# One GpSimd instruction of six tiles in place of two of three: the product by B in a selective scan on eight cores

## The chip, the cores and the metric

The kernel runs as one program on all 8 cores of a Trainium2 chip, the same instructions on each core. Cores 0 to 3 lie on one die and hold the first image of the batch, cores 4 to 7 lie on the other and hold the second. The metric is the device time in microseconds of the slowest core. Before the change the median of 3 runs is 2799.85 us.

## What is computed

Two layers are applied to two images of 96 channels and 96 x 96 pixels. The change touches the first layer's selective scan. A projection and a depthwise convolution give 192 channels, which are laid out in four directions, so 768 channels of 9216 tokens. Each channel has 16 states. Cut to what matters:

```python
def step(h, inps):
    u_t, dt, B_t, C_t = inps
    dA = jnp.exp(dt[:, :, None] * A)
    h = dA * h + (dt * u_t)[:, :, None] * B_t[:, None, :]
    y = jnp.einsum('bdn,bn->bd', h, C_t) + Dv * u_t
    return (h, y)
```

After the scan come a layer norm, a gate and a projection, and then the second layer with scans of another kind and a merge of four directions.

## The kernel before, in words

All four engines and the queues are written out by hand: each engine has its own list of instructions, and semaphores tie them.

The 768 channels are KT = 6 tiles of 128 partitions, the 9216 tokens are NCH = 18 chunks of T = 512. The scan goes through the chunks, and in each chunk through the N = 16 states, so there are 288 turns, numbered g. One turn handles all six tiles of one state over one chunk:

- ScalarE makes the decays, exp(dt * A), six instructions of one tile (`decay`, line 1036), into a pair of PSUM banks that alternate.
- GpSimd makes the product (dt * u) * B, two instructions of three tiles each (`state`, line 821), into a ring of DBU_RING = 3 turns. B of a pair of states is spread over the partitions by a DMA that SyncE issues (`spread_b`, line 661).
- VectorE runs six scans of one tile (`scan`, line 1363). The scan of tile k of turn g waits for its decay and for its product; the semaphore `dBu_ready` counts two a turn, one for each half of three tiles, and line 1358 waits for 2 * g + k // HALF + 1.
- TensorE turns the scanned tiles (line 1738), ScalarE scales them by C (line 1046), and TensorE adds them up.

Beside this, the next chunk's dt and dt * u are prepared: VectorE finishes a softplus (`finish_softplus`, line 1351) in steps 1, 4, 6, 8, 10 and 12 of a chunk, behind the fourth scan of the state, and GpSimd makes dt * u by two tiles (`times_u`, line 800) in steps 5, 9 and 13. Both are left out in the last chunk.

GpSimd's order is set by the loop over `STEPS` at lines 825 to 831. At step s it first, when s is even, copies the last columns of states s - 2 and s - 1 into `carry` for the next chunk (`keep_carry`, line 807), then makes the product of state s + 1, and then, in the three steps named, dt * u. The copy waits for all six scans of state s - 1:

```python
pool.wait_ge(scanned, KT * (g + 1))
pool.tensor_copy(carry[:, n - 1:n + 1, :], last).then_inc(carry_kept, 2)
```

A line of instructions on an engine is worked off in order, so the products of the two next states stand behind that copy. SyncE's `spread_b` for pair p waits until the products of pair p - 2 are made, and `times_u` waits until all products of the chunk before the present one are made.

Of the kernel before, what the change touches and what calls it, by code (L numbers as in the profile page):

```python
# [30 lines left out]
ALU = mybir.AluOpType  # L31
# [23 lines left out]
T = 512  # L55
TB = T // 128
NCH = L // T
KT = 4 * D // 128
PAIRS = KT // 2
HALF = KT // 2  # L60
# [27 lines left out]
H_RING, DBU_RING = 3, 3  # L88
# [26 lines left out]
def vmamba_then_s6(nc, x, win, wdw, wdv, v192, wxp, alog, dp, wdel, wout, w1, b1, yw, yb, wt, bm, ow, ob, const, inner,  # L115
                   pick, out):
    ctx = ExitStack()
    with ctx:
# [3 lines left out]
        def sem(name):  # L122
            return ctx.enter_context(nc.semaphore(name))
# [61 lines left out]
        def lay(at, sizes):  # L185
            out_ = []
            for n in sizes:
                out_.append(arena[:, at:at + n])
                at += n
            assert at <= ARENA, at  # L190
            return out_

        def part_at(name, at, shape):
# [36 lines left out]
        uu, ab, ee, ww, ll, uu_odd, dbu, h, ys, xd, f_out = lay(at_first_u, [  # L230
            4 * T, 2 * T, 2 * T, 2 * T, 2 * T, 4 * T, DBU_RING * KT * T, H_RING * KT * T, PAIRS * T, T, 2 * LAT])
        dt, du = (v.rearrange("p (q k t) -> p q k t", q=2, k=KT) for v in (dt, du))
        dbu = dbu.rearrange("p (q k t) -> p q k t", q=DBU_RING, k=KT)
        h = h.rearrange("p (q k t) -> p q k t", q=H_RING, k=KT)
        bb = bb.rearrange("p (q i t) -> p q i t", q=2, i=2)
# [135 lines left out]
        du_ready = sem("du_ready")  # L371

        B_spread = [sem(f"B_spread_{q}") for q in range(2)]
        dBu_ready = sem("dBu_ready")
        decay_ready = sem("decay_ready")
        scanned = sem("scanned")
# [77 lines left out]
        def wait(eng, semaphore, count):  # L454

            if count > 0:
                eng.wait_ge(semaphore, count)
# [323 lines left out]
        def _(pool):  # L781
# [28 lines left out]
            def state(g):  # L810
                c, n = divmod(g, N)
                pair = g // 2
                if n % 2 == 0:
                    pool.wait_ge(B_spread[pair % 2], 16 * (pair // 2 + 1))
                b = bb[:, pair % 2, n % 2, :].unsqueeze(1).broadcast_to([128, HALF, T])
                for half in range(2):
                    ks = slice(half * HALF, (half + 1) * HALF)
                    pool.wait_ge(du_ready, KT * c + (half + 1) * HALF)

                    wait(pool, scanned, KT * (g - DBU_RING) + (half + 1) * HALF)  # L820
                    pool.tensor_tensor(dbu[:, g % DBU_RING, ks, :], du[:, c % 2, ks, :], b, ALU.mult).then_inc(dBu_ready, 1)  # L821

            for pair in range(PAIRS):
                times_u(0, pair)
            for step in STEPS:
                if is_state(step - 1) and step % 2 == 0:
                    keep_carry(step - 1)
                if is_state(step + 1):
                    state(step + 1)
                if (made := piece(step, DU_AT)) and made[1] % 2:  # L830
                    times_u(made[0], made[1] // 2)
# [1189 lines left out]
```

## Time and profile before

| | us |
|---|---|
| median of 3 runs | 2799.85 (2799.17 to 2806.45) |
| profiled execution, its time | 2827.21 |
| its span on the slowest core, core 4 | 2825.4 |
| its span on the fastest core, core 0 | 2784.0 |
| first to last scan of the first layer, core 4 | 188.4 to 2299.8 |

In the profile an engine's busy time is the union of its instructions' records. The records of neighbouring instructions of one engine overlap a little, so the cost of one instruction in a row of many is read from start to start. A row of the timeline may merge several instructions of one kind: its first number is the start of the first, its second the time to the end of the last.

### The profile page before, as it was taken

Reading aid. Unit: us, or ns where it says so; the run is one execution under the profiler, and the core shown is the slowest. Engines: PE = TensorE matmul, PEld = TensorE weight load, DVE = VectorE, ACT = ScalarE, POOL = GpSimd, SP = SyncE. Lnnn points to the kernel's source line nnn. Section 1 sums busy time; section 2 is a strip of 40 time slices with the busy share of each in tenths; the row PEclk is TensorE's granted clock in tenths of the full one; section 3 lists DMA queues with packets and bytes.
Section 4 is the critical chain, followed back from the end, with each engine's and each line's share of the span. In section 5 each row is a group of like instructions: output and inputs, shape, how many; then the busy total and the mean of one; then the engine's idle time right before and its main releaser. Section 6 shows DMA issues by size and latency. Waiting matters only on the chain.

```text
span 2825.4 us, 43412 instructions; the slowest of 8 cores (2784.0 to 2825.4 us)
## 1 busy us (share of the span) xinstructions
PE 2337.7 (83%) x13662; PEld 1718.1 (61%) x13662; DVE 2579.4 (91%) x2455; ACT 2332.5 (83%) x3899; POOL 2293.5 (81%) x909
## 2 busy tenths in 40 slices
PE   5888788888888888888888888888998667897599
PEld 2746566666666666666666666666676554554498
DVE  5979999999999999999999999999999975699843
ACT  3359999999999999999999999999898875377621
POOL 2359999999999999999999999999999953432310
PEclk9999999999999999999999999999889997776588
DMA  3421112111111111111112111121111433346730
GB/s 92 137 91 50 57 50 64 36 60 57 50 64 43 53 57 50 64 53 60 62 50 75 53 61 55 48 72 50 61 53 39 138 108 107 102 166 218 233 96 9
DMA packets 71882, 215.09 MB, mean 76 GB/s; under 512 B 11548, under 2 KB 16550, under 8 KB 70855
## 3 DMA queue, kind: packets, MB, share of 16 engines
q1 hardware_dynamic: 67300, 198.86, 21.4%
q0 software_dynamic: 3392, 12.98, 1.5%
q8 instruction: 113, 1.85, 0.3%
q14 instruction: 113, 0.93, 0.1%
q10 hardware_dynamic: 964, 0.47, 0.1%
HBM read 136.35 MB, written 75.92 MB: 75 GB/s over the span
## 4 chain that ended last, share of the span: by engine, by line
PE 20%; ACT 18%; DVE 12%; issue 11%; POOL 7%; DMA 1%; DVEq 0%; ACTq 0%; POOLq 0%
ACT banks L1036 7%; PE banks L1738 7%; DVE arena L1363 6%; POOL arena L821 6%; ACT arena L1046 5%; PE banks L1912 4%; PE banks L1733 3%; PE banks L1875 3%; DVE arena L1457 2%; DVE arena L1351 1%; ACT arena L1022 1%; ACT arena L986 1%; DMA h_d<-arena 1%; PE banks L1896 1%; POOL arena L800 1%
## 5 line engine op out<-in xcount | busy, mean ns | idle before, releaser
L1363 DVE TENSOR_TENSOR_SCAN arena<-banks,carry,arena 128x512 f32<-128x512 f32 x1728 | 2047.3, 1258 | 14.7 <-POOL arena L821 6.0
L821 POOL TENSOR_TENSOR arena<-arena 128x1536 f32<-128x1536 f32 x576 | 1967.1, 3443 | 0.2 <-issue 0.2
L1738 PE MATMUL banks<-cst,arena 128*128 128x128 f32 x10584 | 1365.9, 278 | 357.6 <-DVE arena L1363 163.1
L1738 PEld LDWEIGHTS banks<-cst,arena 128*128 128x128 f32 x10584 | 1187.6, 142 | 777.5 <-DVE arena L1363 560.2
L1036 ACT ACTIVATE banks<-arena,aneg 128x512 f32<-128x512 f32 x1728 | 1195.8, 692 | 108.7 <-DVE arena L1363 105.4
L1046 ACT ACTIVATE arena<-banks,cct 128x384 f32<-128x384 f32 x1152 | 650.5, 565 | 16.0 <-PE banks L1738 15.2
L1733 PE MATMUL banks<-arena,cst 128*128 128x512 f32 x612 | 320.1, 606 | 0.7 <-ACT arena L986 0.7
L800 POOL TENSOR_TENSOR arena<-arena 128x1024 f32<-128x1024 f32 x54 | 127.4, 2360 | 28.1 <-DVE arena L1325 28.1
L1457 DVE TENSOR_TENSOR_SCAN arena<-arena 128x768 f32<-128x768 f32 x66 | 117.9, 1811 | 5.1 <-DMA h_d<-arena 1.8
L1875 PE MATMUL banks<-arena 96*128 96x384 f32 x288 | 119.0, 580 | 0.5 <-DVE arena L1437 0.4
L1912 PE MATMUL banks<-y_hi,w 128*128 128x384 f32 x384 | 113.2, 372 | 0.0
L1647 PE MATMUL banks<-arena,wdl 97*128 97x512 f32 x216 | 111.9, 602 | 0.6 <-ACT cct L982 0.3
L1217 ACT CAST y_hi<-arena 128x384 fp32r<-128x384 f32 x48 | 24.6, 513 | 98.4 <-DVE arena L1513 88.2
L1861 PE MATMUL banks<-arena,cst 128*128 128x480 f32 (+1 forms) x192 | 78.3, 570 | 32.8 <-DVE arena L1457 32.8
L1287 DVE SCALAR_TENSOR_TENSOR arena<-arena,taps 128x2304 f32<-128x2304 f32 x32 | 97.3, 3078 | 0.6
L1733 PEld LDWEIGHTS banks<-arena,cst 128*128 128x128 f32 x612 | 94.4, 195 | 2.6 <-ACT arena L986 1.5
L842 POOL TENSOR_TENSOR arena<-arena 128x512 f32<-128x512 f32 (+1 forms) x36 | 35.1, 996 | 74.9 <-ACT arena L1143 74.9
L1875 PEld LDWEIGHTS banks<-arena 96*128 96x128 f32 x288 | 65.8, 230 | 48.8 <-issue 44.0
L878 POOL TENSOR_TENSOR arena<-arena 128x384 f32<-128x384 f32 x24 | 32.3, 1346 | 67.9 <-ACT arena L1165 67.9
L1513 DVE SCALAR_TENSOR_TENSOR arena<-banks,b1s,arena 128x384 f32<-128x384 f32 x48 | 29.1, 614 | 61.5 <-PE banks L1896 59.3
L1861 PEld LDWEIGHTS banks<-arena,cst 128*128 128x128 f32 x192 | 43.0, 289 | 69.3 <-issue 58.3
L1179 ACT COPY arena<-arena 128x1536 f32<-128x1536 f32 x24 | 68.2, 2840 | 16.0 <-DVE arena L1457 16.0
(169 smaller groups left out, 1911.6 us busy)
## 6 DMA issues: line engine op xcount, KB each, us to landing
arena<-bc_d SPq DMA_DIRECT2D x144, 512.0 KB, 3.7
h_d<-arena SPq DMA_DIRECT2D x96, 384.0 KB, 2.4
y_d<-arena SPq DMA_DIRECT2D x17, 768.0 KB, 6.0
arena<-y_d SPq DMA_DIRECT2D x17, 768.0 KB, 5.9
arena<-u_d SPq DMA_DIRECT2D x36, 256.0 KB, 3.7
z_d<-arena SPq DMA_DIRECT2D x27, 256.0 KB, 2.3
arena<-z_d SPq DMA_DIRECT2D x9, 768.0 KB, 4.9
u_d<-arena SPq DMA_DIRECT2D x4, 1152.0 KB, 5.9
```

The source lines that it names most:

```text
L800: pool.tensor_tensor(du[:, m % 2, ks, :], dt[:, m % 2, ks, :], u_of(m, pair), ALU.mult).then_inc(du_ready, 2)
L821: pool.tensor_tensor(dbu[:, g % DBU_RING, ks, :], du[:, c % 2, ks, :], b, ALU.mult).then_inc(dBu_ready, 1)
L1036: act.activation(DA[k % 2][:, :], dt[:, c % 2, k, :], ACT.Exp, scale=aneg[:, n * KT + k:n * KT + k + 1]) \
L1046: act.activation(sc[:, use % SC_RING, :], P[b % 2][:, 0:UC], ACT.Copy, scale=cct[:, c % 3, b, n:n + 1]) \
L1363: dve.tensor_tensor_scan(h[:, g % H_RING, k, :], DA[k % 2][:, :], dbu[:, g % DBU_RING, k, :], carry[:, n, k:k + 1], ALU.mult, ALU.add).the ...
L1457: dve.tensor_tensor_scan(l_h[:, n % HRING, :], a, v, start, ALU.mult, ALU.add).then_inc(l1_scanned, 1)
L1647: pe.matmul(delta_bank(m, i)[:, :], wdl[:, i * 128:(i + 1) * 128], xd[0:97, :], start=True, stop=True) \
L1733: pe.matmul(delta_bank(m, i)[:, :], ident, part[:, i % 2, :], start=False, stop=True, skip_group_check=True) \
L1738: return pe.matmul(to, of, ident, start=first, stop=True, is_transpose=True, skip_group_check=True)
L1861: mm = pe.matmul(to[:, at:at + n_], ident, of, start=True, stop=True)
L1875: pe.matmul(bank[i % 2 * 3 + j][:, 0:R4], l_w[:, w * 128:(w + 1) * 128], xr[:, r * R4:(r + 1) * R4], start=True, stop=True).then_inc(l1_ps ...
L1912: mm = pe.matmul(bank[j][:, 0:TM], w, y, start=(n + i == 0), stop=(n == 2 * NDIR - 1 and i == 2))
```

## The change

The two instructions of three tiles become one of six, and the semaphore is raised by two at its end. The waits ahead of it name six tiles in place of three: all six of dt * u, and all six scans of the turn three back. B is broadcast over six tiles in place of three. Nothing else differs.

```diff
-                b = bb[:, pair % 2, n % 2, :].unsqueeze(1).broadcast_to([128, HALF, T])
-                for half in range(2):
-                    ks = slice(half * HALF, (half + 1) * HALF)
-                    pool.wait_ge(du_ready, KT * c + (half + 1) * HALF)
-
-                    wait(pool, scanned, KT * (g - DBU_RING) + (half + 1) * HALF)
-                    pool.tensor_tensor(dbu[:, g % DBU_RING, ks, :], du[:, c % 2, ks, :], b, ALU.mult).then_inc(dBu_ready, 1)
+                b = bb[:, pair % 2, n % 2, :].unsqueeze(1).broadcast_to([128, KT, T])
+                pool.wait_ge(du_ready, KT * (c + 1))
+
+                wait(pool, scanned, KT * (g - DBU_RING + 1))
+                pool.tensor_tensor(dbu[:, g % DBU_RING, :, :], du[:, c % 2, :, :], b, ALU.mult).then_inc(dBu_ready, 2)
```

## Rows read from the trace of the kernel before

**Rows 1.** Spans and mean granted clock of the cores: core 3 and core 4.

```profile
core 3: 2798.2 us, clock 0.968
core 4: 2825.4 us, clock 0.938
```

**Rows 2.** Busy time by engine in a stretch of the scan: columns as named.

```profile
core 4: us, PE busy (x) PEld busy (x) DVE busy (x) ACT busy (x) POOL busy (x), PEclk, DMA share, GB/s
600.00:1200.00 600.00, 501.17 (x3321) 371.66 (x3319) 598.04 (x524) 570.15 (x980) 600.00 (x222) 1.00 0.17 55
```

**Rows 3.** Groups by line in the scan: busy us, mean ns, then idle before.

```profile
L1363 DVE TENSOR_TENSOR_SCAN arena<-banks,carry,arena 128x512 f32<-128x512 f32 x1728 | 2047.3, 1258 | 14.7 <-POOL arena L821 6.0 <-ACT banks L1036 4.9 <-issue 2.1
L821 POOL TENSOR_TENSOR arena<-arena 128x1536 f32<-128x1536 f32 x576 | 1967.1, 3443 | 0.2 <-issue 0.2
...
L800 POOL TENSOR_TENSOR arena<-arena 128x1024 f32<-128x1024 f32 x54 | 127.4, 2360 | 28.1 <-DVE arena L1325 28.1
...
L1351 DVE SCALAR_TENSOR_TENSOR arena<-arena,banks 128x512 f32<-128x512 f32 x102 | 67.5, 662 | 3.6 <-PE banks L1733 3.5
```

**Rows 4.** Busy time by chunk on core 4, columns as in rows 2.

```profile
305.54:422.81 117.27, 97.83 (x642) 72.00 (x642) 116.73 (x103) 111.35 (x192) 117.27 (x44) 1.00 0.17 55
...
1008.47:1125.54 117.07, 97.79 (x643) 71.97 (x642) 116.74 (x103) 111.58 (x192) 117.07 (x44) 1.00 0.16 55
1944.75:2067.17 122.42, 111.50 (x644) 83.40 (x644) 117.87 (x104) 109.97 (x191) 120.32 (x44) 0.85 0.17 55
2067.17:2186.75 119.58, 103.08 (x632) 78.48 (x632) 117.37 (x104) 108.84 (x187) 116.19 (x43) 0.90 0.15 50
```

**Rows 5.** The same on core 0, one late chunk.

```profile
1945.02:2062.12 117.10, 98.45 (x644) 72.47 (x644) 116.67 (x103) 111.26 (x191) 117.10 (x44) 1.00 0.18 58
```

**Rows 6.** Timeline of GpSimd in one chunk, and its last copy: start us, us.

```profile
907.67 0.21 POOL L807 COPY carry<-arena 128x12 f32<-128x12 f32 x1
907.83 13.67 POOL L821 TENSOR_TENSOR arena<-arena 128x1536 f32<-128x1536 f32 x4
921.45 0.20 POOL L807 COPY carry<-arena 128x12 f32<-128x12 f32 x1
...
935.23 2.37 POOL L800 TENSOR_TENSOR arena<-arena 128x1024 f32<-128x1024 f32 x1
937.55 0.19 POOL L807 COPY carry<-arena 128x12 f32<-128x12 f32 x1
...
2299.97 0.20 POOL L807 COPY carry<-arena 128x12 f32<-128x12 f32 x1 [7.09 <-DVE arena L1363]
```

**Rows 7.** Timeline of VectorE: one step of softplus, and the last scans.

```profile
924.93 0.66 DVE L1351 SCALAR_TENSOR_TENSOR arena<-arena,banks 128x512 f32<-128x512 f32 x1
925.51 1.28 DVE L1363 TENSOR_TENSOR_SCAN arena<-banks,carry,arena 128x512 f32<-128x512 f32 x1
...
2249.22 50.61 DVE L1363 TENSOR_TENSOR_SCAN arena<-banks,carry,arena 128x512 f32<-128x512 f32 x43
```

**Rows 8.** Line 807, the carry copies: what they waited for (us, times).

```profile
L807 POOL COPY carry<-arena x144: 184/186/244, 205.2 to 2300.0; 128x12 f32<-128x12 f32 x144
...
  DVE arena L1363: 13.7, 12
```

**Rows 9.** Timelines of GpSimd and VectorE, a scan that waited for a product.

```profile
294.94 3.43 POOL L821 TENSOR_TENSOR arena<-arena 128x1536 f32<-128x1536 f32 x1
...
298.46 1.28 DVE L1363 TENSOR_TENSOR_SCAN arena<-banks,carry,arena 128x512 f32<-128x512 f32 x1 [0.51 <-issue]
```

**Rows 10.** First products and first scan, core 4, then core 0.

```profile
184.86 3.42 POOL L821 TENSOR_TENSOR arena<-arena 128x1536 f32<-128x1536 f32 x1
...
188.41 1.28 DVE L1363 TENSOR_TENSOR_SCAN arena<-banks,carry,arena 128x512 f32<-128x512 f32 x1 [6.00 <-POOL arena L821]
...
184.23 6.82 POOL L821 TENSOR_TENSOR arena<-arena 128x1536 f32<-128x1536 f32 x2
...
188.64 1.28 DVE L1363 TENSOR_TENSOR_SCAN arena<-banks,carry,arena 128x512 f32<-128x512 f32 x1 [6.85 <-ACT banks L1036]
```

**Rows 11.** DMA issues of the page: KB each, us to landing.

```profile
arena<-bc_d SPq DMA_DIRECT2D x144, 512.0 KB, 3.7
```

## The prediction

> **What bounds the kernel now.** I read the cores first. The profiled execution ran on a slow die: cores 4 to 7 end up to 27 us later than core 3, whose 2798.2 us is the span that fits the median of the runs shown, 2799.85 us [rows 1]. So the sum is made twice, for core 4, whose execution took 2827.21 us, and for an undisturbed core.
>
> Then the engines in a stretch from the middle of the scan. In 600 us GpSimd is busy 600.00, VectorE 598.04, ScalarE 570.15 [rows 2]. Two engines are full at once, so occupancy alone does not say which one sets the pace. The groups of instructions say what fills them: 576 products on GpSimd at 3443 ns and 1728 scans on VectorE at 1258 ns [rows 3].
>
> Then the scan by chunks, cut at the first scan of each. A chunk takes 117.27 or 117.07 us; the 14 chunks from 305.54 to 1944.75 take 1639.21 us, so 117.09 each. GpSimd is busy in all of it [rows 4]. Core 0 shows the same 117.10 in a chunk where core 4 took 122.42; there and in the next, 119.58, core 4's TensorE was granted 0.85 and 0.90 on average, so part of the time the lower of its levels of 1.2 and 2.4 GHz, after 1.00 in the chunks before, and GpSimd was not the limit [rows 4, 5].
>
> Now each engine's own need in a chunk, by start-to-start spacing. GpSimd: from one carry copy to the product behind it 0.16, four products in 13.62 (907.83 to 921.45), so 3.405 each, and a product with u takes 2.32 (935.23 to 937.55) [rows 6]. A chunk has 32 products, 8 copies and 3 products with u: 108.96 + 1.28 + 6.96 = 117.2, the measured period. VectorE: 43 scans in a row took 50.61, so (50.61 - 1.26) / 42 = 1.175 each; a step of softplus, 102 in the scan, takes 0.58 (924.93 to 925.51) [rows 3, 7]. A chunk has 96 and 6: 16 states of 7.05 plus 3.48 = 116.28. So GpSimd is the limit, VectorE follows 0.81 us a chunk below it.
>
> The point to see is how VectorE follows. The scan of a state begins when three of its six tiles are there, and the products are never far ahead: GpSimd's last copy waited 7.09, the six scans of one state [rows 6], so the last product ended about when the last state's scans began. And GpSimd has a second tie to VectorE: before every odd state's products it copies two carries, and that copy waits for all six scans of the odd state before (line 806). At present it waits there 12 times of 144, 13.7 us in all, since GpSimd is late anyway [rows 8].
>
> **The change, part by part.** *One instruction for two.* The product with u has two tiles (1024 elements) and takes 2360 ns, the product by B has three (1536) and takes 3443 ns, so one more tile of 512 costs 1083 ns [rows 3]. Six tiles then take 3.443 + 3 x 1.083 = 6.69 as recorded, 3.405 + 3.249 = 6.65 from start to start, against 6.81 for two. The saving is 0.16 a state. It is bracketed: the least is nothing (6.81); the most is a whole instruction's fixed cost, for which the copy of 12 elements, 0.16 from start to start, is the nearest row [rows 6]. I take 6.65, the straight line through two sizes of the same operation, and keep 6.81. The Trainium skill (GPSIMD Engine Reference, section 3.1) gives 4497 ns for a two-input add of 2048 elements and about 2.6 cycles an element; an estimate from it leaves some 60 ns of fixed cost, thus 6.75 and 19 us on top of the sum below; no run here shows that size.
>
> *GpSimd's own need* becomes 16 x 6.65 + 1.28 + 6.96 = 114.6 a chunk, below VectorE's 116.28. So it no longer sets the pace by its work; it catches up and comes to stand at the carry copy. From there on the two engines are tied in a loop, and the price lies in that loop.
>
> *What a scan now waits for.* The first scan of a state needs the whole product, 6.69 instead of 3.44 after its start. Prices of the loop: the last scan is recorded until 2299.83 and the copy that waited for it starts at 2299.97, 0.14 later [rows 6, 7]; recorded ends lie 0.08 behind the spacing (1.258 against 1.175), so 0.22 from VectorE's turn to the copy. At the other end a product from 294.94 to 298.37 let a waiting scan start at 298.46, 0.09 later [rows 9].
>
> Plain pair: from the end of an odd state, 0.22 + 0.16 + 6.69 + 0.09 = 7.16 until the next odd state may start; VectorE meanwhile scans the even state, 7.05, or 7.63 with a softplus. Where there is no softplus it stands 0.11. That holds for the even states 0 and 2: 0.22 a chunk.
>
> Pair with a product by u (steps 5, 9 and 13 of a chunk, behind the products of states 6, 10 and 14): the next copy is then late by the product with u, and the odd state behind it has to wait for its whole product. From the end of state 3 to the start of state 7: 0.22 + 0.16 + 6.65 + 6.65 + 2.32 + 0.16 + 6.69 + 0.09 = 22.94. VectorE's own time for states 4, 5 and 6 is 21.15 + 2 x 0.58 = 22.31: it stands 0.63. From 7 to 11 the same, 0.63. From 11 to 15 only one softplus lies between (state 12): 22.94 - 21.73 = 1.21. After each of these GpSimd is ahead again at the next copy (the product of the even state ends 0.4 before the odd state's scans do), so every loop starts afresh.
>
> *Sum.* 0.22 + 0.63 + 0.63 + 1.21 = 2.69 a chunk; 116.28 + 2.69 = 118.97 against 117.09, +1.88. Seventeen chunks prepare the next one's u: 17 x 1.88 = +32.0. The last chunk has neither softplus nor u: 8 plain pairs, 8 x 0.11 = +0.9. At the start the first scan waits for six tiles: 6.69 + 0.09 = 6.78 after the first product's start, where it was 4.41 on core 0 (188.64 - 184.23) and 3.55 on core 4 (188.41 - 184.86) [rows 10]: +2.4 and +3.2. Together +35.3 on an undisturbed core. In core 4's profiled execution two chunks are held by other engines and change little: 15 x 1.88 + 0.9 + 3.2 = +32.3, so about 2859.5 against 2827.21. Against the median: 2799.85 + 35.3 = 2835.
>
> *What costs nothing.* The dropped wait and issue are inside the spacings used. The wait for the ring of three now names the state three back as a whole; it never decides, since the carry copy already waited for a later state. B for a pair is fetched once the pair two back is multiplied, a landing of 3.7 us [rows 11] beside 13.3 us of the pair between; without that cover it would be 3.7 us a pair. The semaphore still reaches the same count at the end of a state, so SyncE's queue and the product with u, which wait for whole states, see no difference; SyncE's stores are not behind a later wait. ScalarE and TensorE wait more, and have the room: 111.35 and 97.83 of 117.27 [rows 4]. VectorE's own waits for ScalarE, 4.9 us in all [rows 3], partly fall into the new gaps; the rest, up to 5 us, is in the upper end. Stages after the scan are untouched.
>
> **Rivals.** *Faster:* GpSimd is the fullest engine, and relieved of 0.16 x 16 = 2.6 us a chunk it lets VectorE run at its own 116.28. The place is the carry copy: if GpSimd never stood there, or the product behind it were short enough, all of 0.81 x 17 = 13.8 would come in, less 2.4 at the start: 2799.85 - 11.4 = 2788. The Trainium skill (Perfetto Trace Analysis, Identifying the Most-Contended Engine) says to find the engine with the highest occupancy and optimize it first, which is GpSimd here by a narrow margin. Against it: eleven products of a chunk lie on the loop (three in each u pair, one in each plain one), so the gaps shrink to 0.81 only at 6.47 a product, a saving of 0.34, twice the whole fixed cost in the rows. Chance 0.04.
>
> *No difference:* the gaps come about but half as deep, say because the copy waits less than I read (0.22), or because the scans drift so that GpSimd's waits and VectorE's fall together; then 0 to 8 us, about 2804. For it: VectorE already shows a gap of 0.51 behind a product with u [rows 9] and lives with it. Against: the order on GpSimd's queue is fixed and the waits name whole states. Chance 0.07.
>
> *The instruction doesn't get cheaper* (the engine works through six tiles as through two times three): 6.81, then 11 x 0.16 = 1.76 more a chunk, 17 times, and about 1.3 in the last: 2835 + 31 = 2866. For it: nothing of that size has run here. Chance 0.13.
>
> **How the numbers follow.** The forecast, gaps as worked out, has 0.76. Its own range is 2826 (each of the five gaps 0.1 smaller: 17 x 0.5) to 2845 (waits for ScalarE on top, 5 us, and a product 0.03 longer, 5.6). The range for 8 in 10 leaves out the faster case and most of no difference at the low end, and reaches up to a product that got no cheaper: 2815 to 2868. About 0.3%, 8.4 us, is what a measurement of this kernel can tell from no change. Faster by more: 0.04. Within: 0.07. Slower: 0.89.
>
> **What would show it.** Right: the six-tile product at about 6.69 in 288 instructions; GpSimd no longer at 100% but standing before 5 of 8 carry copies a chunk, about 90 in all; VectorE idle before a scan, released by the product, some 51 times for 0.5 to 1.2 us, about 47 us in all with the start, always at states 7, 11 and 15; chunks of 119.0. Wrong: chunks of 116.3 to 116.6 with no idle VectorE (the faster case), or a product of 6.8 with chunks near 120.7. It would also be wrong if GpSimd still never stood at the copy: then the saving never arrived.

## The result and the profile after

The changed kernel took 2871.9 us in the median of 6 runs (2858.14 to 2892.74). The ratio to the kernel before is 1.0215, with a 95% interval of 1.0166 to 1.0265. In some runs of every kernel here one die is held at a lower granted clock and the time is 1 to 2% longer, so the times below are of runs without such a die (the ratios leave the others out only in part), and the profiled execution of the change, 2884.12 us, is read on core 4, on the die that was free of it. So read, the change stands at 2858.14 to 2859.69 and the kernel before at about 2800: the change costs some 59 us.

First the spans of the slowest core and of core 4, then the groups on the page of the slowest, core 2, that answer to [rows 3]: busy us and mean ns, then the idle time before and what ended most of it.

```profile
core 2: 2882.2 us, clock 0.929
...
core 4: 2857.2 us, clock 0.965
```

```profile
L1361 DVE TENSOR_TENSOR_SCAN arena<-banks,carry,arena 128x512 f32<-128x512 f32 x1728 | 2054.1, 1261 | 61.2 <-ACT banks L1034 33.5
L819 POOL TENSOR_TENSOR arena<-arena 128x3072 f32<-128x3072 f32 x288 | 1928.1, 6720 | 0.2 <-POOL arena L800 0.2
...
L807 POOL COPY carry<-arena 128x12 f32<-128x12 f32 x144 | 28.7, 199 | 104.8 <-DVE arena L1361 104.8
```

The product got cheaper as a whole, 1928.1 us busy where it was 1967.1, with 6720 ns for six tiles. And yet GpSimd now stands, 104.8 us, always before the copy of the carries; before, that was 13.7 [rows 8]. VectorE was idle 14.7 us before its scans [rows 3] and is idle 61.2.

The chunks of core 4, cut at the first scan of each, as in [rows 4]; the second is one of the long ones, the last is the last chunk:

```profile
core 4: us, PE busy (x) PEld busy (x) DVE busy (x) ACT busy (x) POOL busy (x), PEclk, DMA share, GB/s
436.65:556.05 119.40, 97.83 (x642) 72.03 (x642) 117.03 (x103) 111.72 (x192) 115.10 (x27) 1.00 0.17 52
556.05:678.94 122.89, 101.24 (x653) 77.13 (x654) 117.11 (x104) 111.36 (x191) 116.10 (x29) 0.96 0.17 50
...
2244.53:2358.47 113.94, 77.05 (x586) 63.34 (x586) 113.66 (x97) 97.79 (x162) 101.57 (x23) 1.00 0.32 98
```

GpSimd is busy 115.10 of 119.40 where it was full, VectorE 117.03, and no engine is full any more. That is what two engines that wait for each other by turns would leave. The timeline of GpSimd and then of VectorE in the first of these chunks shows it turn by turn (start us, us to the end of the last, idle before it):

```profile
465.98 0.19 POOL L807 COPY carry<-arena 128x12 f32<-128x12 f32 x1 [0.71 <-DVE arena L1361]
466.13 13.38 POOL L819 TENSOR_TENSOR arena<-arena 128x3072 f32<-128x3072 f32 x2
479.48 2.35 POOL L800 TENSOR_TENSOR arena<-arena 128x1024 f32<-128x1024 f32 x1
481.79 0.18 POOL L807 COPY carry<-arena 128x12 f32<-128x12 f32 x1
481.94 13.37 POOL L819 TENSOR_TENSOR arena<-arena 128x3072 f32<-128x3072 f32 x2
496.03 0.19 POOL L807 COPY carry<-arena 128x12 f32<-128x12 f32 x1 [0.72 <-DVE arena L1361]
...
542.02 13.38 POOL L819 TENSOR_TENSOR arena<-arena 128x3072 f32<-128x3072 f32 x2
```

```profile
485.74 2.45 DVE L1361 TENSOR_TENSOR_SCAN arena<-banks,carry,arena 128x512 f32<-128x512 f32 x2
488.74 11.86 DVE L1361 TENSOR_TENSOR_SCAN arena<-banks,carry,arena 128x512 f32<-128x512 f32 x10 [0.55 <-issue]
...
518.78 11.86 DVE L1361 TENSOR_TENSOR_SCAN arena<-banks,carry,arena 128x512 f32<-128x512 f32 x10 [0.54 <-issue]
...
531.14 16.55 DVE L1361 TENSOR_TENSOR_SCAN arena<-banks,carry,arena 128x512 f32<-128x512 f32 x14
548.83 8.48 DVE L1361 TENSOR_TENSOR_SCAN arena<-banks,carry,arena 128x512 f32<-128x512 f32 x7 [1.15 <-ACT banks L1034]
```

The copy at 465.98 has waited 0.71 for VectorE, two products and the product with u follow, the next copy is late, and the first product behind it, from 481.94 for 6.72, ends at 488.66; the scans of state 7 start 0.08 later. The same gap comes before state 11, and 1.15 before state 15. The releasers named there are to be read with care: a wait for several things is put down to one of them. The 1.15 are put down to ScalarE, but the product that began at 542.02 ended 6.72 later, at 548.74, and the scan started at 548.83.

To count all of it, I took the starts of all 1728 scans and what each has above 1.175 (and 0.58 where a softplus lies between), from 40 ns on, and sorted it by what ended last ahead of it: the product or a decay. Waits for a decay right behind a softplus are left out; they are 0.1, 0.5 and 1.4 us in the three lines.

```
us in the scan                 product   decay
before, core 0 (clock 1.00)        1.9     9.0
change, core 4                    45.8    20.9
change, TensorE filled, core 4    46.0     8.9
```

### The profile page after: what moved, and what is told of

Its sections match the earlier page's. It is cut to its first block, busy times and chain, and to the rows that moved or that the text cites. A ratio compares the mean times of both kernels' runs of the same rounds, so it can differ in the third digit from the quotient of the medians.

```text
span 2882.2 us, 42982 instructions; the slowest of 8 cores (2842.5 to 2882.2 us)
## 1 busy us (share of the span) xinstructions
PE 2360.6 (82%) x13662; PEld 1736.7 (60%) x13662; DVE 2586.9 (90%) x2455; ACT 2333.9 (81%) x3899; POOL 2260.5 (78%) x621
## 4 chain that ended last, share of the span: by engine, by line
POOL 29%; PE 23%; issue 17%; DVE 15%; ACT 13%; DMA 2%; ACTq 1%; DVEq 0%; POOLq 0%; SPq 0%
POOL arena L819 27%; PE banks L1736 8%; DVE arena L1361 7%; ACT banks L1034 5%; ACT arena L1044 4%; PE banks L1910 4%; PE banks L1731 3%; PE banks L1873 3%; DVE arena L1285 2%; DVE arena L1455 2%; DVE arena L1349 1%; PE banks L1894 1%; POOL arena L800 1%; DMA h_d<-arena 1%; ACT arena L1053 1%
## 5 line engine op out<-in xcount | busy, mean ns | idle before, releaser
L1361 DVE TENSOR_TENSOR_SCAN arena<-banks,carry,arena 128x512 f32<-128x512 f32 x1728 | 2054.1, 1261 | 61.2 <-ACT banks L1034 33.5
L819 POOL TENSOR_TENSOR arena<-arena 128x3072 f32<-128x3072 f32 x288 | 1928.1, 6720 | 0.2 <-POOL arena L800 0.2
L1736 PE MATMUL banks<-cst,arena 128*128 128x128 f32 x10584 | 1380.1, 281 | 388.2 <-ACT arena L1044 186.8
L1736 PEld LDWEIGHTS banks<-cst,arena 128*128 128x128 f32 x10584 | 1203.2, 144 | 809.7 <-DVE arena L1361 590.9
L807 POOL COPY carry<-arena 128x12 f32<-128x12 f32 x144 | 28.7, 199 | 104.8 <-DVE arena L1361 104.8
```

Source lines behind the costliest of these rows:

```text
L819: pool.tensor_tensor(dbu[:, g % DBU_RING, :, :], du[:, c % 2, :, :], b, ALU.mult).then_inc(dBu_ready, 2)
L1361: dve.tensor_tensor_scan(h[:, g % H_RING, k, :], DA[k % 2][:, :], dbu[:, g % DBU_RING, k, :], carry[:, n, k:k + 1], ALU.mult, ALU.add).the ...
L1736: return pe.matmul(to, of, ident, start=first, stop=True, is_transpose=True, skip_group_check=True)
```

## The experiments

**1. The product ahead of the copy.** The change, with two steps of GpSimd's loop exchanged:

```diff
-                if is_state(step - 1) and step % 2 == 0:
-                    keep_carry(step - 1)
                 if is_state(step + 1):
                     state(step + 1)
+                if is_state(step - 1) and step % 2 == 0:
+                    keep_carry(step - 1)
```

Expected: 

> The changed kernel with two lines of GpSimd's loop in the other order: at step s the product of state s + 1 goes ahead of the copy of the carries of states s - 2 and s - 1. Theory (loop through the copy): no product stands behind a wait for the odd state just before it, GpSimd needs 114.8 us a chunk and VectorE 116.28 and some waits for ScalarE, so VectorE sets the pace: chunks of 116.5 to 117.0 where the changed kernel has 119.45, no gap before states 7, 11 and 15, and a total of 2790 to 2803. Rival (the coarse wait alone: a scan that needs six tiles comes later whatever the order): gaps and chunks stay, 2855 to 2862.

Measured: ratio to the kernel before 1.0036 (1.0007 to 1.0064), 2803.41 to 2806.44 us. The three gaps are gone. A chunk on core 0, and what VectorE waited for in the whole scan:

```profile
425.75:542.43 116.68, 97.81 (x642) 72.03 (x642) 116.60 (x103) 111.50 (x192) 116.47 (x28) 1.00 0.16 53
```

```profile
  POOL arena L819: 9.5, 1
  ACT banks L1034: 6.5, 11
```

The one wait for a product is the very first. So the order on GpSimd's queue decides: with the same instructions and the same six-tile wait, about 55 of the 59 us come back. The totals lie 0.4 to 3.4 us above the range that was expected. The chunk shown is one of the shorter ones: over 17 chunks core 0 averages 117.1, no less than in the kernel before.

**2. The same exchange in the kernel before.** The diff is the same.

Expected: 

> The kernel before with the same two lines in the other order, two instructions of three tiles as they were. Theory: GpSimd's own 117.2 us a chunk is the limit there and the copy's wait takes nothing from it, so no difference: 2796 to 2803, chunks of 117.1. Rival (the copy's place costs by itself, so the first experiment tells nothing of the change): the 13.7 us of waits at the copy come back, about 2786.

Measured: 1.0066 (1.0041 to 1.0091), with 2807.66 and 2808.61 us: neither range, some 6 us slower than the kernel before, whose times beside it reach from 2797.36 to 2808.45. VectorE's waits on core 0:

```profile
  ACT banks L1036: 11.0, 14
  POOL carry L807: 3.9, 8
```

A new wait: the scan of the next odd state needs the copy (line 1362), and the copy now stands behind both products of that state, 0.98 us too late in the first chunk. On this core it accounts for 3.9 us; what the rest of the 6 is was not followed. Where GpSimd has no time to spare, the exchange is itself a coarser wait. In experiment 1 GpSimd is ahead, and it costs nothing.

**3. The six-tile wait without the long instruction.** The kernel before, with one number changed:

```diff
-                dve.wait_ge(dBu_ready, 2 * g + k // HALF + 1)
+                dve.wait_ge(dBu_ready, 2 * g + 2)
```

Expected: 

> The kernel before, two instructions of three tiles, but the scan of a state's first tile waits for both (VectorE's wait names 2 g + 2 for every tile). Theory: the six-tile wait and GpSimd's copy make the loop also without the long instruction, with 6.81 instead of 6.65 us a state in it: gaps of about 1.1, 1.1 and 1.7 before states 7, 11 and 15, chunks of 120.7 to 121.2, and a total of 2865 to 2890, slower than the change. Rival (the long instruction itself is what costs, by its length on the engine or the port): 2797 to 2805.

Measured: 1.037 (1.0337 to 1.0404), with 2890.61 and 2896.97 us, just above the range. The gaps before states 7, 11 and 15 on core 4, in the timeline of VectorE:

```profile
490.52 11.86 DVE L1363 TENSOR_TENSOR_SCAN arena<-banks,carry,arena 128x512 f32<-128x512 f32 x10 [1.00 <-ACT banks L1036]
...
521.02 11.86 DVE L1363 TENSOR_TENSOR_SCAN arena<-banks,carry,arena 128x512 f32<-128x512 f32 x10 [1.00 <-ACT banks L1036]
...
551.50 9.65 DVE L1363 TENSOR_TENSOR_SCAN arena<-banks,carry,arena 128x512 f32<-128x512 f32 x8 [1.57 <-ACT banks L1036]
```

With the 0.08 by which records overlap these are 1.08, 1.08 and 1.65, as expected of 6.81 a state. (ScalarE is named as the releaser, but by the ends of the records the product came last here too.) So the long instruction is not what costs. It is what softens the blow: the wait alone costs some 90 us, with the long instruction 59.

**4. A short product with u.** The change, with dt * u cut to 8 columns from the third chunk on:

```diff
-                pool.tensor_tensor(du[:, m % 2, ks, :], dt[:, m % 2, ks, :], u_of(m, pair), ALU.mult).then_inc(du_ready, 2)
+                w_ = T if m < 2 else 8
+                pool.tensor_tensor(du[:, m % 2, ks, 0:w_], dt[:, m % 2, ks, 0:w_], u_of(m, pair)[:, :, 0:w_], ALU.mult).then_inc(du_ready, 2)
```

Expected: 

> The changed kernel where, from the third chunk on, dt * u is worked out for the first 8 of 512 columns alone (the rest of dt * u is left out), so that GpSimd's product with u takes some 0.25 us in place of 2.32. Theory (the three large gaps come of the product with u between two copies): 22.94 - 2.1 = 20.8 is below VectorE's 21.7 to 22.3, so the gaps before states 7, 11 and 15 go, those of 0.13 of the plain pairs stay; chunks of 116.7 to 117.2 from the third on, total 2798 to 2815. Rival (the gaps come of the six-tile wait in every state, with u or without): chunks of 118.5 or more, total above 2840.

Measured: 1.0037 (1.0021 to 1.0053), 2807.62 to 2815.83 us, at the upper end of the range. A chunk on core 4:

```profile
430.58:547.58 117.00, 97.80 (x642) 71.99 (x642) 116.82 (x103) 111.59 (x192) 108.97 (x27) 1.00 0.18 53
```

GpSimd was spared 6 us a chunk, VectorE got 2.4 of it (119.40 to 117.00): what lay in the gaps.

**5. TensorE kept going.** In the long chunks VectorE waits for ScalarE at the end. There TensorE, beside its turns of scanned tiles, does 16 small matmuls that prepare a bias for the later merge (line 1710, the weight fold). On core 4 of the change, the timeline of VectorE and of TensorE there, and TensorE's granted clock:

```profile
676.51 1.28 DVE L1361 TENSOR_TENSOR_SCAN arena<-banks,carry,arena 128x512 f32<-128x512 f32 x1 [2.28 <-ACT banks L1034]
678.94 1.28 DVE L1361 TENSOR_TENSOR_SCAN arena<-banks,carry,arena 128x512 f32<-128x512 f32 x1 [1.14 <-ACT banks L1034]
```

```profile
667.34 2.37 PE L1736 MATMUL banks<-cst,arena 128*128 128x128 f32 x15 [2.02 <-DVE arena L1361]
670.96 1.51 PE L1736 MATMUL banks<-cst,arena 128*128 128x128 f32 x6 [1.26 <-ACT arena L1044]
672.27 3.41 PE L1710 MATMUL banks<-ybt,arena 128*128 128x1 f32 x16
```

```profile
664.00:668.00 4.00, 1.98 (x18) 1.77 (x17) 3.08 (x3) 3.53 (x7) 4.00 (x1) 1.00 0.00 0
668.00:670.00 2.00, 1.71 (x11) 1.31 (x9) 1.75 (x2) 0.37 (x1) 2.00 (x2) 0.62 0.23 74
...
672.00:674.00 2.00, 2.00 (x12) 2.00 (x11) 2.00 (x2) 1.17 (x2) 2.00 (x1) 0.50 0.00 0
```

The same place in the kernel before, also on core 4, in the timeline of TensorE:

```profile
649.70 1.83 PE L1738 MATMUL banks<-cst,arena 128*128 128x128 f32 x15 [2.03 <-DVE arena L1363]
652.50 0.85 PE L1738 MATMUL banks<-cst,arena 128*128 128x128 f32 x6 [0.97 <-ACT arena L1046]
653.18 1.84 PE L1712 MATMUL banks<-ybt,arena 128*128 128x1 f32 x16
```

Both have a pause of about 2.02 us. Behind it the kernel before goes on at full clock on this core, with 1.84 us for the 16 small matmuls; in the change the granted clock falls to 0.50, the lower of its two levels (1.2 GHz), in the turn right behind it, the second pause is 1.26 in place of 0.97, and the 16 matmuls take 3.41.

Such a fall is not new. On core 0 of the kernel before, at the end of the same chunk and behind a pause of 2.03 us, the clock falls too, for some 3 us, and VectorE then waits 0.73 for a decay:

```profile
650.00:652.00 2.00, 2.00 (x11) 1.73 (x10) 2.00 (x3) 1.49 (x3) 2.00 (x1) 0.50 0.00 0
```

In the change there is more of it. The time at 0.50, summed from 20 us behind the first scan to the end of the 17th chunk, is 24 to 34 us on cores 4 to 7 of the change and 0 to 10 on a core of the kernel before; in experiment 3, with larger gaps, it is 31 to 65. The edit, in `turn_h`:

```diff
-                pe.wait_ge(scanned, KT * (g + 1))
                 wait(pe, y_scaled, TB * g + b - 1)
+                if g % N == N - 2 and b == 0:
+                    for i in range(18):
+                        turn(P[0][:, 0:128], h[:, (g - 1) % H_RING, i % KT, 0:128], i == 0)
+                pe.wait_ge(scanned, KT * (g + 1))
```

Expected: 

> The changed kernel with 18 turns of an older tile added on TensorE (into a bank that the next turns write over), once a chunk, in the pause ahead of the turns of state 14. The changed kernel shows TensorE granted 0.50 for 3 to 10 us at the ends of chunks 0, 3, 6, 9 and 12 of core 4, and there VectorE waits up to 2.4 us for ScalarE before the sixth tile of state 15 and 1.2 and 1.8 us before the first two of the next chunk. Theory (the pause before state 15 leaves TensorE idle, it falls to the lower clock, ScalarE waits for its turns and VectorE for ScalarE): with the pause filled the clock stays at 1.00 there, these waits shrink to the 0.27 and 0.36 of the kernel before, chunks keep 119.45, and the total falls by about 15 us from the change's 2858 to 2860: 2840 to 2848. Rival (ScalarE's own order and the weight fold at the end of these chunks make the waits, whatever the clock): waits and total stay, 2856 to 2866.

Measured: 1.0159 (1.0099 to 1.022), 2852.68 to 2854.34 us, between the two ranges. The same place on core 4:

```profile
666.21 4.60 PE L1736 MATMUL banks<-cst,arena 128*128 128x128 f32 x39 [1.87 <-ACT cct L980]
670.65 1.84 PE L1710 MATMUL banks<-ybt,arena 128*128 128x1 f32 x16
```

```profile
666.00:674.00 8.00, 7.79 (x70) 7.65 (x71) 6.83 (x7) 5.42 (x10) 7.91 (x2) 1.00 0.20 66
```

The clock stays at 1.00, the same 16 matmuls take 1.84 us, and the waits for decays fall from 20.9 to 8.9, those of the kernel before (the table above). The waits before products stay, 46.0. So 12 us of waits on this core go with the lower clock. The total came down by 5 us and not by 15: the filler costs about 0.3 in most chunks, and the slowest core of the changed kernel is not the same in every run. In experiment 1, without the gaps and without filler, these waits are 10.9 on core 0 and the time at 0.50 is 0 to 10 us on cores 0 to 3: the added falls of the clock come with the gaps. How a gap brings them, and why at the ends of some chunks and not of others, was not tried and stays open.

**6. Three products split again.** The change, with halves in states 7, 11 and 15 and in the first of all (shown is the start of `state`; the loop goes over `parts`):

```diff
+                parts = 2 if g == 0 or n in (7, 11, 15) else 1
+                tiles = KT // parts
```

Expected: 

> The changed kernel with the product split in two of three tiles again in states 7, 11 and 15 and in the very first state, one instruction of six in all others. Theory: those three are the places where a scan stood behind a product with u, and with half a product to wait for (3.4 us sooner) none of the gaps of 0.63 to 1.23 is left; the gaps of 0.13 stay, so chunks of 116.8 to 117.3, no loss at the start, and a total of 2794 to 2806. Rival (the loop is not at these states but spread over all, or GpSimd's total work decides): gaps move to other states and the total stays above 2830.

Measured: 1.014 (1.0053 to 1.0227), 2824.4 and 2831.27 us: far above the first range, and at the lower edge of the rival's. Chunks take 118.0, and a gap now stands before state 8, in the timeline of VectorE on core 0, and another before the next chunk:

```profile
603.36 4.81 DVE L1365 TENSOR_TENSOR_SCAN arena<-banks,carry,arena 128x512 f32<-128x512 f32 x4 [0.32 <-issue]
```

The products on GpSimd there; the last of these three is the whole one of state 8, and it ends at 603.28:

```profile
589.72 13.56 POOL L823 TENSOR_TENSOR arena<-arena 128x1536 f32<-128x1536 f32 x3
```

In the loop as I had worked it out, GpSimd is ahead again after each gap. That held because of the gap: without it VectorE is 0.6 to 1.2 us sooner at state 8 and at state 0, and those have whole products to wait for. That reading was not tried by itself. The rival's first half was right here: the gaps move on, and the waits for products on core 0 come to 23.1 us, half of 45.8.

**7. Experiment 1 with the first product split.** Both edits shown, with `g == 0` alone as the condition for halves.

Expected: 

> The first experiment (the product ahead of the copy of the carries) with the very first state's product in two of three tiles. Theory: VectorE sets the pace with 116.28 us a chunk and 0.4 to 0.7 of waits for ScalarE; the first scan starts 2.4 to 3.2 us sooner than in the first experiment, so 2798 to 2803, level with the kernel before or a little ahead. Rival (the first experiment lost its gain elsewhere than at the start): the same as the first experiment, 2803 to 2806.

Measured: 1.0001 (0.9968 to 1.0035), 2799.33 to 2809.40 us with the median at 2804.2. No difference from the kernel before, and none from experiment 1 that these runs could tell: the times spread over both ranges. The eighth chunk on core 7, the same one as 1008.47 to 1125.54 in [rows 4]:

```profile
1011.12:1128.19 117.07, 97.81 (x643) 71.99 (x642) 116.73 (x103) 111.59 (x192) 114.73 (x27) 1.00 0.16 55
```

Before, this chunk took 117.07 too, with VectorE busy 116.74 and GpSimd all the time. Now GpSimd has 2.3 us to spare and the chunk is no shorter. So with the loop opened VectorE sets the pace, and what GpSimd saves ends there. No version tried beats the kernel before.

## Why the prediction was right, and where it was short

*The limit before.* The step that failed is this one: GpSimd sets the pace, VectorE follows 0.81 us a chunk below it. GpSimd was busy all the time, but the two were level. VectorE waited for products 1.9 us in the whole scan (core 0, the table above), and with GpSimd relieved a chunk takes the same 117.07 (experiment 7). VectorE's 116.28 counted only undisturbed scans and softplus; by itself it needs 116.7 to 117.1 in most chunks (experiments 1 and 7). The 0.81 x 17 = 13.8 us between are 9.0 of waits for decays, 1.9 for products and about 3 of scans that lie 1.177 apart on average, not 1.175. So there was almost nothing for GpSimd to give.

*The price of the instruction.* 6.69 forecast, 6.72 measured. The saving was real, 1967.1 to 1928.1 us, and worth nothing by itself. From start to start the rows had led to 6.65; two products here take 13.38 as recorded, so it is about 6.66 from one to the next. The estimate from the Trainium skill's figures (GPSIMD Engine Reference, section 3.1) had been 6.75. The row was the better guide.

*The loop.* The copies wait, the late ones come behind the product with u, and the gaps stand before states 7, 11 and 15. Forecast 0.63, 0.63, 1.21 and 0.11 twice a chunk; measured, with the overlap of 0.08, 0.63, 0.62 and 1.23, and in the two plain pairs 0.1 to 0.3, in 14 places of 34. Over the scan, 46.6 us forecast (2.69 x 17 and 0.9) and 45.8 measured. GpSimd stood at the copy some 93 times, as forecast (core 4, 103.6 us). That the order of the copy makes the loop is shown by experiment 1, that the product with u does by 4, that the six-tile wait does by 3.

*The sum, +35 against +59.* The term that was mis-sized is +1.88 a chunk, 116.28 + 2.69 against 117.09; from the first scan to the last chunk the chunks of core 4 average 120.46, so +3.37. Two things were wrong in it. The gaps came nearly as forecast, but they were set against 0.81 a chunk that VectorE did not have: the 9 us of waits for decays that there were before lie elsewhere in the chunk and stay beside the gaps. And 12 us more came in, where TensorE's granted clock fell to 0.50 at the ends of chunks; the prediction put all waits for ScalarE at up to 5 us, partly inside the gaps. The 12 go with TensorE filled (8.9, experiment 5) and with the gaps taken away (10.9, experiment 1), so they come with the gaps, by a way that was not settled. With these, 43.9 (products, 45.8 less 1.9) + 11.9 (decays, 20.9 less 9.0) + about 3 at the start make the 59.

*The range.* The forecast's own range, 2826 to 2845, was missed. The time fell into the wide one, to 2868, because that made room for a product that got no cheaper, and this is not what happened: that part was luck. The direction and the loop were not.

*The rivals.* "Faster" failed where it was said to: the most occupied engine was relieved and the time went up, since its queue was tied to the next engine; even untied (experiment 7) nothing came of it, as VectorE needed the whole chunk by itself. The Trainium skill (Perfetto Trace Analysis, Identifying the Most-Contended Engine) says to optimize the engine of the highest occupancy first. Here that was GpSimd, by 600.00 to 598.04 us [rows 2], and it did not pay. "No difference" and "doesn't get cheaper" fell with the measured gaps and the 6.72.

## What to carry to other kernels

Where two engines hand work to each other in order, count the loop (which instruction waits for whom, and what stands behind it on its queue), not only each engine's busy time: a cheaper instruction that is handed over later can lengthen the loop. Before merging instructions, look for a wait in the same queue that names the consumer, and for an occasional extra instruction (here the product with u) that the finer hand-over had hidden. An engine that is busy all the time need not set the pace: look at how long the next one waits for it, here 1.9 us of a scan of 2104. And a need summed from undisturbed instructions leaves out the engine's own small waits, which a gap elsewhere does not absorb.

## What was not expected of the hardware

Short gaps on VectorE and GpSimd (0.6 to 1.2 us) went with a lower clock of a third engine, TensorE: 24 to 34 us at 0.50 per core in place of 0 to 10 (experiment 5 says over which stretch). At such a chunk's end the fold's 16 matmuls took 3.41 in place of 1.84 us, and VectorE waited 2.28, 1.14 and 0.81 us in a row for its decays. TensorE's pause ahead of it is not enough for that: behind the same 2.03 us the kernel before stays at full clock on core 4, and on core 0 falls for some 3 us only. The price of a six-tile product is a straight line through those of two and three tiles: 2360, 3443 and 6720 ns, where the line gives 6692.
